# Re-ordering the attention stage of a decoder kernel around one unit's encoding: the next unit's first steps placed between this one's, one pass in place of two

## The chip, the cores and the metric

One core of one Trainium2 chip runs the whole kernel as one program. The metric is the device time of one execution in microseconds (us), as the median of several runs; the profile is of one further execution. Engines are named as in the profile: PE (TensorE), DVE (VectorE), ACT (ScalarE), POOL (GpSimd), SP (the queue that issues the DMAs).

## What is computed

Two decoder layers on `x` of shape (2, 1024, 256). Layer 0 is a state-space mixer, a cross attention and a quantized feed-forward. Layer 1 begins with self attention with a contextual position encoding, which is the stage that the change touches; cross attention and a feed-forward follow. Per batch entry and head (2 x 16 = 32 heads, 1024 rows, head width 64) that stage is:

```python
G = sigmoid(sim)                                   # sim = q k^T
P = flip(cumsum(flip(G)))                          # position of each key, counted in gates
P = minimum(P, 63)
E = einsum('bnc,ct->bnt', q, pos_emb)              # 64 values per query row
w = P - floor(P)
cope = w * take_along_axis(E, ceil(P)) + (1 - w) * take_along_axis(E, floor(P))
out = softmax(sim + cope) @ v
```

## The kernel before, in words

The program has four parts one after another: constants, layer 0, attention (`build_attention`), layer 1's rest. Attention works in units: a unit is one head and half of its rows, that is four tiles of 128 query rows (`UT = 4`), so 64 units. Keys are stored in reverse order, so the running sum of gates begins at column 0.

Encoding a unit (`encode`, L1880). Only the first 256 keys (`WB`) are gated: by then the sum of gates has nearly always reached its cap of 63, and all later keys have the same encoding, 0 relative to it. PE makes the scores for the gates (`gate_scores`) and the 64-entry table of slopes (`make_table`). ACT turns scores into gates by tanh and a copy (`gate`) and reads the table out (`read_table`). DVE sums the gates by four scans (L1887) into `posn`, offset by 64, so that the top 16 bits of the float hold the exponent and seven bits of mantissa: six of the floor and one of the fraction. It takes the floor out with a shift and a mask (L1897, `floors16`). To fetch the slope that belongs to each floor, a butterfly of six levels runs: at each level, from 5 down to 0, ACT first copies the lower half everywhere (`lay`, L1809) and DVE then overwrites it where a bit is set (`pick`, L1914). The bit masks of levels 5 and 4 are made by DVE (`lift` L1905, `bit` L1909), of levels 3 to 1 by 14 ACT instructions (`lift_by_scalar`, L1797) and one DVE mask; level 0 uses `odd` (L1937). The slopes times the steps of the floor (`steps16`, L1917, and L1945) are summed by four more scans (L1948) into `cope`, and L1951 gives `slants`, the part with the fraction, which PE adds to the scores.

Attending to a unit. For each of the four tiles PE computes the 1024 scores (`attend`) and adds slants (`take_slants`), DVE adds `cope` and takes the row maximum (`logits_of`, L2050), ACT takes the exponential (L1814), PE transposes (`turn`, L1670), ACT copies (`turned`, L1821), and PE multiplies by v (`apply`, L1683). `finish` (L2056, L2059) divides by the row sum and SP stores.

Each engine has its own instruction list, written out by hand; semaphores order them between engines. On DVE `link(x)` issues an instruction and waits until it is complete, `link.tick(x)` only counts it, and `link.sync()` waits for all that were counted. The list of DVE encodes unit n + 1 while it attends to unit n: `logits_of(n, 0)` to `logits_of(n, 3)` stand in the encoding at `between(0)` to `between(3)` (L1899, L1924, L1932, L1939). `cope` has two buffers for that, everything else of an encoding one.

Where a row has not reached the cap after 256 keys, `extra` follows the encoding: `count_low` on PE adds up flags of such rows, DVE reduces them to one number (L1927), every engine loads it into a register and branches. The taken branch encodes 64 further keys (`encode_more`, L1970) and, if needed, more blocks. The branch not taken only adds to semaphores.

The 64 units run as two passes of a loop (`Fori`) of 32 units each. Between passes all engines meet (`end_of_pass`, L102), and POOL clears the semaphores. Each unit encodes the next one, so the last unit of each pass encodes the unit after it, and the last of all encodes a unit that is not used: 65 encodings. SP loads the q, k and v of a head four heads ahead, and at the end reloads the first four.

## Time and profile before

| | us |
|---|---|
| median of 3 runs (lowest, highest) | 3029.48 (3026.05, 3036.71) |
| the profiled execution, its own time | 3030.25 |
| its span, first to last instruction | 3028.3 |
| DVE busy in the span | 2334.5 (77%) |
| PE busy | 2389.3 (79%) |
| ACT busy | 1817.9 (60%) |
| attention, first encoding scan to the first DMA of the next part | 760.09 to 2602.41 |

The page's averages cover parts with different limits. The attention stage takes 1842 us of the 3028, and it has to be read by itself.

### The profile page before, as it was taken

The numbers are of one execution on the slowest core, as the hardware profiler recorded it, in microseconds if no ns is written. First come the engines' busy times: TensorE is split into PE (matmuls) and PEld (weight loads), VectorE is DVE, ScalarE is ACT, GpSimd is POOL, SyncE is SP. The second block draws the span as 40 slices with busy tenths as digits, with TensorE's granted clock in tenths as the row PEclk, the third lists the DMA queues.
The fourth block names the chain that finished last, engine by engine and source line by source line (L and its number), as shares of the span: only waits on it lengthen the run. The fifth ranks groups of instructions, "written<-read, shape, count | busy, mean of one in ns | idle before, by whom it ended". The sixth has DMA issues, their size and how long they took to land. (4 is left out here: it accounts for less than half of the span.)

```text
span 3028.3 us, 45874 instructions
## 1 busy us (share of the span) xinstructions
PE 2389.3 (79%) x17428; PEld 1690.0 (56%) x17428; DVE 2334.5 (77%) x3832; ACT 1817.9 (60%) x3118; POOL 226.0 (7%) x143
## 2 busy tenths in 40 slices
PE   6899999984586778668888677888868856699998
PEld 5777777762354555445555455555535534466765
DVE  3555555554899999999999799999999999255454
ACT  2444445541687788668888688888868857222111
POOL 0000000002011001011001001111101100000000
PEclk9999999996799899889999899999989988799999
DMA  4022222224212112112111112121211211623120
GB/s 135 5 60 63 63 63 63 64 60 102 44 36 40 28 41 37 26 26 49 28 41 37 27 41 37 26 49 28 49 26 28 49 26 28 164 67 96 53 82 7
DMA packets 297806, 150.81 MB, mean 50 GB/s; under 512 B 200257, under 2 KB 289474, under 8 KB 297154
## 3 DMA queue, kind: packets, MB, share of 16 engines
q1 hardware_dynamic: 297410, 146.05, 20.6%
q8 instruction: 185, 3.03, 0.4%
q14 instruction: 211, 1.73, 0.2%
HBM read 99.88 MB, written 46.14 MB: 48 GB/s over the span
## 5 line engine op out<-in xcount | busy, mean ns | idle before, releaser
L1589 PE MATMUL banks_at<-at_k,at_q 128*128 128x512 bf16 (+2 forms) x3126 | 563.0, 318 | 128.2 <-DVE at_minus_top L2050 126.5
L1589 PEld LDWEIGHTS banks_at<-at_k,at_q 128*128 128x128 bf16 x3126 | 246.0, 101 | 306.8 <-DVE at_minus_top L2050 138.0
L1809 ACT COPY at_routed<-at_routed 128x1024 f32<-128x1024 f32 x325 | 339.1, 1043 | 122.9 <-DVE at_routed L1914 117.1
L1683 PEld LDWEIGHTS banks_at<-at_probs_t,at_v 128*64 128x64 f32 x4096 | 218.3, 136 | 276.3 <-ACT at_probs_t L1821 206.9
L1683 PE MATMUL banks_at<-at_probs_t,at_v 128*64 128x128 f32 x4096 | 280.2, 279 | 113.5 <-ACT at_probs_t L1821 113.5
L1914 DVE COPY_PREDICATED at_routed<-at_lifted,at_routed 128x1024 f32<-128x1024 int16 x260 | 343.2, 1320 | 20.2 <-ACT at_routed L1809 17.1
L1659 PE MATMUL banks_at<-at_slants,keep_ident 128*128 128x256 f32 x514 | 279.6, 633 | 71.7 <-DVE at_slants L1951 71.7
L2050 DVE CUSTOM_DVE_ANT_0 at_logits<-banks_at,at_cope 128x1024 f32<-128x1024 f32 x256 | 311.0, 1215 | 2.2
L1569 POOL MEMSET at_cope<- 128x3072 f32 x65 | 173.2, 2664 | 1631.9 <-DVE at_minus_top L2050 1557.1
L1814 ACT ACTIVATE at_logits<-at_logits,at_minus_top 128x1024 f32<-128x1024 f32 x256 | 292.5, 1143 | 4.0
L1670 PE MATMUL banks_at<-keep_ident,at_logits 128*128 128x128 f32 x2048 | 294.2, 290 | 0.0
L1797 ACT ACTIVATE at_lifted<-at_floors 128x128 int16<-128x128 int16 (+2 forms) x910 | 271.2, 373 | 32.5 <-DVE at_floors L1897 32.5
L1821 ACT COPY at_probs_t<-banks_at 128x1024 f32<-128x1024 f32 x256 | 258.1, 1008 | 44.3 <-PE banks_at L1670 44.3
L1670 PEld LDWEIGHTS banks_at<-keep_ident,at_logits 128*128 128x128 f32 x2048 | 243.1, 149 | 62.7 <-issue 48.3
L1887 DVE TENSOR_TENSOR_SCAN at_posn<-at_gates,at_cap 128x256 f32<-128x256 f32 x260 | 158.3, 672 | 40.0 <-issue 16.8
L1948 DVE TENSOR_TENSOR_SCAN at_cope<-at_one,at_slopes,at_passed 128x256 f32<-128x256 f32 x260 | 174.2, 732 | 2.3
L1659 PEld LDWEIGHTS banks_at<-at_slants,keep_ident 128*128 128x128 f32 x514 | 101.1, 207 | 120.9 <-DVE at_slants L1951 87.5
L1809 ACT COPY at_routed<-at_slopes 128x1024 f32<-128x1024 f32 x65 | 68.1, 1048 | 122.9 <-DVEq L1954 101.5
L1618 PE MATMUL banks_at<-at_low,at_one 128*1 128x4 f32 x130 | 12.4, 166 | 149.4 <-DVE at_low L1894 149.4
L1909 DVE TENSOR_SCALAR at_lifted<-at_lifted 128x1024 int16<-128x1024 int16 (+1 forms) x195 | 116.3, 596 | 2.3
L959 ACT ACTIVATE l_lmat<-banks_l,l_minus_cum 128x128 f32<-128x128 f32 x256 | 72.7, 371 | 62.2 <-PE banks_l L673 62.2
L1618 PEld LDWEIGHTS banks_at<-at_low,at_one 128*1 128x1 f32 x130 | 7.3, 80 | 163.1 <-issue 142.8
(313 smaller groups left out, 4144.9 us busy)
## 6 DMA issues: line engine op xcount, KB each, us to landing
at_k<-scratch_k SPq DMA_DIRECT2D x36, 384.0 KB, 5.1
scratch_q<-l_q SPq DMA_DIRECT2D x16, 768.0 KB, 5.9
scratch_k<-l_k SPq DMA_DIRECT2D x16, 768.0 KB, 5.2
l_w<-in_L_ffn_w SPq DMA_DIRECT2D x16, 704.0 KB, 5.9
at_q<-scratch_q SPq DMA_DIRECT2D x72, 128.0 KB, 3.0
at_q<-scratch_q SPq DMA_DIRECT2D x36, 256.0 KB, 3.9
at_k<-scratch_k SPq DMA_DIRECT2D x36, 256.0 KB, 5.8
at_v<-scratch_v SPq DMA_DIRECT2D x36, 256.0 KB, 6.0
```

The costliest lines, as they stand in the source:

```text
L1569: nc.gpsimd.memset(cope[:, m % 2, :, WB:S], 0.0).then_inc(sig["filled"], 1)
L1589: last = nc.tensor.matmul(out, q[:, slot, tile, query_part, :], keys(key_part), start=(step == 0), stop=(step == len(PRODUCTS) - 1))
L1659: nc.tensor.matmul(bank[:, 2, 0:WB], ident[:], slants[:, m % 2, :, t], start=False, stop=False)
L1670: last = nc.tensor.transpose(bank[:, 4 + m // 4, (m % 4) * P:(m % 4 + 1) * P], logits[:, done % 2, m * P:(m + 1) * P], ident[:])
L1683: last = nc.tensor.matmul(bank[half:half + DH, 6, t * P:(t + 1) * P], v[:, slot, m, :], probs_t[:, done % 2, m * P:(m + 1) * P], start=(m ...
L1797: last = nc.scalar.activation(windows[:, :, r, :], starts[:, :, r, :], ACT.Copy, scale=scale, bias=scale * (h - 1 - r))
L1809: nc.scalar.copy(out, lower).then_inc(sig["laid"], 1)
L1814: nc.scalar.activation(logits[:, done % 2, :], logits[:, done % 2, :], ACT.Exp, scale=-1.0, bias=minus_top[:, n % 2, t:t + 1], accum_out=t ...
L1821: nc.scalar.copy(probs_t[:, done % 2, :], bank[:, 4:6, :].rearrange("p n c -> p (n c)")).then_inc(sig["turned_out"], 1)
L1914: nc.vector.copy_predicated(out, mask_of(level), upper).then_inc(sig["picked"], 1)
L1948: link.tick(nc.vector.tensor_tensor_scan(cope[:, m % 2, t, 0:WB], ones, passed[:, :, t], slope_rows[:, KNOTS - 1, t:t + 1], ALU.mult, ALU. ...
L2050: nc.vector.tensor_tensor_reduce(logits[:, done % 2, :], bank[:, 2:4, :].rearrange("p n c -> p (n c)"), cope[:, n % 2, t, :], -1.0, 3.0e38 ...
```

## The change

- DVE, ACT and PE get new lists. The first steps of unit n + 2 (scans, lifts of levels 5 and 4, bit of level 4) stand between the levels of unit n + 1's butterfly, and the four `logits_of(n, t)` stand between them too. `posn`, `floors16` and `lifted` get two buffers, `cope` has one. Most waits of DVE on its own instructions now name the instruction that is needed (`link.until(count)`) and stand some instructions after it.
- `floors16` is made by ACT (`floors`): a copy of the top 16 bits minus a constant, which gives the floor doubled plus the first bit of the fraction. Masks and lifts are doubled to suit. `odd` becomes a shift and a mask. A step of the floor is found as unequal parities in place of a difference.
- One pass of 64 units, written out, with no loop, no meeting in the middle, and no encoding or loads beyond the last unit.
- `slants` is made before the four `cope` scans, and `gate_scores` is placed early in PE's unit.
- In `encode_more` the mask of a level is one add and one mask without a wait each, in place of a copy, an add and a mask with a wait after each. Blocks 3 and 4 no longer have a branch of their own.

```diff
-HEADS = 16
+HEADS = 32
-        posn = sb("posn", [P, WB, UT])
+        posn = sb("posn", [P, 2, WB, UT])
-        floors16 = sb("floors16", [P, WB, UT], I16)
+        floors16 = sb("floors16", [P, 2, WB, UT], I16)
-        lifted = sb("lifted", [P, LEVELS - 1, WB, UT], I16)
+        lifted = sb("lifted", [P, 2, LEVELS - 1, WB, UT], I16)
-        cope = sb("cope", [P, 2, UT, S])
+        cope = sb("cope", [P, UT, S])
...
+            def floors(m):
+                act.wait_ge(sig["scanned"], UT * (m + 1))
+                words = flat(posn[:, m % 2]).bitcast(I16).rearrange("p (n two) -> p n two", two=2)[:, :, 1]
+                nc.scalar.activation(flat(floors16[:, m % 2]), words, ACT.Copy, scale=1.0,
+                                     bias=-float(OFFSET_WORD)).then_inc(sig["floors16"], 1)
...
+            def step_between(halved):
+                link.until(halved)
+                return link.tick(nc.vector.tensor_tensor(steps16[:, 1:WB, :], odd[:, 1:WB, :], odd[:, 0:WB - 1, :],
+                                                         ALU.not_equal))
...
+            def parity(m):
+                return link.tick(nc.vector.tensor_scalar(odd[:], floors16[:, m % 2], 1, 1, ALU.logical_shift_right,
+                                                         ALU.bitwise_and))
...
# the list of PE
+            for n in range(count):
+                more, gates_more = n + 1 < count, n + 2 < count
+                if gates_more:
+                    gate_scores(n + 2)
+                attend(n, 1)
+                take_slants(n, 1)
+                if more:
+                    count_low(n + 1)
+                if n:
+                    fold_halves(n - 1)
+                if gates_more:
+                    make_table(n + 2)
+                turn(n, 0)
+                attend(n, 2)
+                take_slants(n, 2)
+                turn(n, 1)
+                attend(n, 3)
+                take_slants(n, 3)
+                apply(n, 0)
+                turn(n, 2)
+                if more:
+                    attend(n + 1, 0)
+                apply(n, 1)
+                turn(n, 3)
+                if more:
+                    take_slants(n + 1, 0)
+                apply(n, 2)
+                apply(n, 3)
...
# the list of ACT for unit n, m = n + 1, h = n + 2 (conditions for the last units left out)
+                lay(m, 5), lift_by_scalar(m, 1), halves_out(n - 1), lay(m, 4), exponential(n, 0),
+                gate_tanh(h), lay(m, 3), gate(h), turned(n, 0), exponential(n, 1), lay(m, 2),
+                floors(h), turned(n, 1), lay(m, 1), exponential(n, 2), read_table(h), lay(m, 0),
+                gate_ahead(h), exponential(n, 3), turned(n, 2), lift_by_scalar(h, 3),
+                lift_by_scalar(h, 2), turned(n, 3), extra(m)
# the list of DVE for unit n, in the same way
+                bit(m, 5), logits_of(n, 0), pick(m, 5), parity(m), mark_low(m), fraction(m),
+                bit(m, 3 to 1), pick(m, 4), invert(n - 1), raise_flag(m), logits_of(n, 1),
+                finish(n - 1), pick(m, 3), scan(h), logits_of(n, 2), pick(m, 2), step_between(m),
+                lift(h, 4), lift(h, 5), pick(m, 1), bit(h, 4), logits_of(n, 3), pick(m, 0),
+                pass_first(m), pass_steps(m), slant(m), encode(m), extra(m)
...
# in encode_more
-                    link(nc.vector.tensor_copy(windows, starts))
-                    link(nc.vector.tensor_tensor(lifted[:, level - 1, every, :], lifted[:, level - 1, every, :],
-                                                 lifts[:, level - 1, every, :], ALU.add))
-                    link(nc.vector.tensor_scalar(lifted[:, level - 1, every, :], lifted[:, level - 1, every, :],
-                                                 1 << level, None, ALU.bitwise_and))
+                    more.tick(nc.vector.tensor_tensor(windows, starts, lifts[:, level - 1, every, :].rearrange(
+                        "p (i r) t -> p i r t", r=1 << level), ALU.add))
...
+                    more.tick(nc.vector.tensor_scalar(lifted_m[:, level - 1, every, :], lifted_m[:, level - 1, every, :],
+                                                      2 << level, None, ALU.bitwise_and))
```

## Rows read from the trace of the kernel before

**Rows 1.** Page, busy time of each engine over the span.
```profile
PE 2389.3 (79%) x17428; PEld 1690.0 (56%) x17428; DVE 2334.5 (77%) x3832; ACT 1817.9 (60%) x3118; POOL 226.0 (7%) x143
```

**Rows 2.** Busy time by stretches: two whole units, then 2 us inside the first.
```profile
core 0: us, PE busy (x) PEld busy (x) DVE busy (x) ACT busy (x) POOL busy (x), PEclk, DMA share, GB/s
1598.10:1624.28 26.18, 21.67 (x174) 14.57 (x174) 25.48 (x39) 21.88 (x39) 2.67 (x1) 0.93 0.03 7
1624.28:1650.50 26.22, 20.61 (x174) 13.49 (x175) 25.55 (x39) 22.13 (x39) 2.67 (x1) 1.00 0.35 67
...
1600.10:1602.10 2.00, 0.44 (x8) 0.12 (x3) 1.89 (x4) 1.30 (x5) 0.00 (x0) 1.00 0.03 8
...
1604.10:1606.10 2.00, 2.00 (x9) 1.47 (x8) 1.93 (x4) 1.35 (x6) 0.00 (x0) 0.50 0.00 0
```

**Rows 3.** DVE's timeline of one unit: start us, duration us, line, [idle before].
```profile
839.77 2.42 DVE L1887 TENSOR_TENSOR_SCAN at_posn<-at_gates,at_cap 128x256 f32<-128x256 f32 x4
842.38 0.69 DVE L1897 TENSOR_SCALAR at_floors<-at_posn 128x1024 int16<-128x1024 int16 x1
842.99 1.22 DVE L2050 CUSTOM_DVE_ANT_0 at_logits<-banks_at,at_cope 128x1024 f32<-128x1024 f32 x1
...
844.73 0.68 DVE L1917 TENSOR_TENSOR at_steps<-at_floors 128x1020 int16<-128x1020 int16 x1
845.33 0.68 DVE L1905 TENSOR_TENSOR at_lifted<-at_floors,at_lifts 128x1024 int16<-128x1024 int16 x1
846.05 0.43 DVE L1909 TENSOR_SCALAR at_lifted<-at_lifted 128x1024 int16<-128x1024 int16 x1
846.51 1.33 DVE L1914 COPY_PREDICATED at_routed<-at_lifted,at_slopes 128x1024 f32<-128x1024 int16 x1
...
856.38 0.42 DVE L1937 TENSOR_SCALAR at_odd<-at_floors 128x1024 int16<-128x1024 int16 x1
857.01 1.31 DVE L1914 COPY_PREDICATED at_routed<-at_lifted,at_routed 128x1024 f32<-128x1024 int16 x1 [0.21 <-ACT at_routed L1809]
...
860.90 1.22 DVE L1945 TENSOR_TENSOR at_passed<-at_steps,at_routed 128x1020 f32<-128x1020 int16 x1
862.16 2.68 DVE L1948 TENSOR_TENSOR_SCAN at_cope<-at_one,at_slopes,at_passed 128x256 f32<-128x256 f32 x4
864.75 1.20 DVE L1951 SCALAR_TENSOR_TENSOR at_slants<-at_frac,at_routed 128x1024 f32<-128x1024 f32 x1
865.92 2.44 DVE L1887 TENSOR_TENSOR_SCAN at_posn<-at_gates,at_cap 128x256 f32<-128x256 f32 x4
```

**Rows 4.** DVE's timeline at the ends of the two passes, and SP's after it.
```profile
787.12 2.44 DVE L1887 TENSOR_TENSOR_SCAN at_posn<-at_gates,at_cap 128x256 f32<-128x256 f32 x4 [2.50 <-POOLq L110]
...
1676.92 0.18 DVE L2056 RECIPROCAL at_inv<-at_total 128x4 f32<-128x4 f32 x1
...
1694.06 2.44 DVE L1887 TENSOR_TENSOR_SCAN at_posn<-at_gates,at_cap 128x256 f32<-128x256 f32 x4 [12.43 <-issue]
...
2590.71 0.42 DVE L2059 TENSOR_TENSOR at_out<-banks_at,at_inv 128x256 f32<-128x256 f32 x1 [4.10 <-PE banks_at L1693]
2602.41 0.39 SPq L2182 DMA_DIRECT2D l_wq_t<-in_L_w_q_t  x1
```

**Rows 5.** ACT's groups by line and form in the unit from 1598.10.
```profile
L1809 ACT COPY at_routed<-at_routed 128x1024 f32<-128x1024 f32 x5 | 5.2, 1044 | 1.9 <-DVE at_routed L1914 1.8
...
L1797 ACT ACTIVATE at_lifted<-at_floors 128x512 int16<-128x512 int16 x2 | 1.1, 619 | 0.0
```

**Rows 6.** DVE's timeline around one taken extra block, in it its level masks.
```profile
969.43 1.20 DVE L1951 SCALAR_TENSOR_TENSOR at_slants<-at_frac,at_routed 128x1024 f32<-128x1024 f32 x1
...
973.47 0.22 DVE L2017 COPY at_lifted<-at_floors 128x256 int16<-128x256 int16 x1
...
977.70 0.15 DVE L2024 TENSOR_REDUCE at_flags<-banks_at 1x1 int32<-1x4 f32 x1
...
986.83 2.44 DVE L1887 TENSOR_TENSOR_SCAN at_posn<-at_gates,at_cap 128x256 f32<-128x256 f32 x4 [1.71 <-DVEq L1510]
```

More of the change, by code:

```diff
@@ L1436, in build_attention @@
         count = HEADS * per_head
[L1437 removed]
+        units = [(n // per_head % SLOTS, n % per_head) for n in range(count)]
         READY = 2 + LEVELS - 1
[L1439 removed]
         turns = HEADS // SLOTS
@@ new lines, in _ @@
+            extra(0)
+            for n in range(count):
+                more, gates_more = n + 1 < count, n + 2 < count
[25 more added lines that the diff above has]
+                apply(n, 3)
+                if more:
+                    extra(n + 1)
@@ L1843, in _ @@
[L1843 to L1873 removed]
+            gate_tanh(0)
@@ new lines, in _ @@
+            gate(0)
+            read_table(0)
+            gate_ahead(0)
+            lay(0, 5)
+            read_table(1)
+            gate_ahead(1)
+            floors(0)
+            lift_by_scalar(0, 3)
+            lift_by_scalar(0, 2)
+            lift_by_scalar(0, 1)
+            lay(0, 4)
+            gate_tanh(1)
+            gate(1)
+            lay(0, 3)
+            lay(0, 2)
+            floors(1)
+            lay(0, 1)
+            lay(0, 0)
+            lift_by_scalar(1, 3)
+            lift_by_scalar(1, 2)
@@ new lines, in _ @@
+            extra(0)
+            for n in range(count):
+                m, h = n + 1, n + 2
+                more, gates_more = m < count, h < count
+                if more:
+                    lay(m, 5)
+                    lift_by_scalar(m, 1)
+                if n:
+                    halves_out(n - 1)
+                if more:
+                    lay(m, 4)
+                exponential(n, 0)
+                if gates_more:
+                    gate_tanh(h)
+                if more:
+                    lay(m, 3)
+                if gates_more:
+                    gate(h)
+                turned(n, 0)
+                exponential(n, 1)
+                if more:
+                    lay(m, 2)
+                if gates_more:
+                    floors(h)
+                turned(n, 1)
+                if more:
+                    lay(m, 1)
+                exponential(n, 2)
+                if gates_more:
+                    read_table(h)
+                if more:
+                    lay(m, 0)
+                if gates_more:
+                    gate_ahead(h)
+                exponential(n, 3)
+                turned(n, 2)
+                if gates_more:
+                    lift_by_scalar(h, 3)
+                    lift_by_scalar(h, 2)
+                turned(n, 3)
+                if more:
+                    extra(m)
@@ L2080, in _ @@
             dve.wait_ge(ready, READY)
[L2081 to L2088 removed]
+            scan(0)
+            mark_low(0)
+            lifted4 = lift(0, 4)
@@ new lines, in _ @@
+            stepped = step_between(halved)
+            link.until(bit3)
+            pick(0, 3)
+            scan(1)
+            pick(0, 2)
+            pass_first(0)
+            pick(0, 1)
+            lifted4 = lift(1, 4)
+            lift(1, 5)
+            pick(0, 0)
+            link.until(lifted4)
+            bit4 = bit(1, slice(3, 4), 2 << 4)
+            passed_all = pass_steps(0, stepped)
+            slant(0, cut)
+            encoded = encode(0, passed_all)
+            extra(0)
```

572 lines of the change are left out of this document (277 added, 295 removed).

## The prediction

> **What bounds the kernel now.** The page comes first: PE 79% and DVE 77% busy over the span [rows 1]. These are means over four parts, so they name no bound for attention. Next the timeline of DVE, to find the period of a unit: the scans L1887 start at 839.77 and again at 865.92, 26.15 us apart [rows 3], and two later units take 26.18 and 26.22 [rows 2]. Then the busy time in exactly those two stretches: DVE 25.48 and 25.55 of 26.2, ACT about 22, PE 20.61 at full clock and 21.67 where the granted clock averaged 0.93 [rows 2]. The reader is to see that DVE has no idle worth the name, while ACT has some 4 us and PE 4.5 to 5.6 us per unit. The waits of PE on L2050 and of ACT on L1914 are waits for a full DVE, so they cost nothing by themselves. A unit gets shorter only by what leaves DVE's list, or by DVE's own small gaps.
>
> Those gaps are in the spacing of DVE's instructions, not in its idle time. An add that nobody waits for gives way after 0.60 (844.73 to 845.33). The same add followed by a wait for it gives way after 0.72 (845.33 to 846.05), and the mask behind it after 0.46 (846.05 to 846.51) for a duration of 0.43 [rows 3]. Durations of neighbours overlap by 0.08 to 0.11, and a wait on one's own result takes the overlap away and adds 0.03. So a wait costs 0.12 us though the trace shows both engines' time as busy.
>
> Outside the units: pass one runs from 787.12 to 1676.92, that is 889.8 us for 32 units. 32 x 26.17 is 837.4, and 52.4 is over. Pass two runs from 1694.06 to 2586.6 (2590.71 less its 4.10 of waiting), 55.1 over [rows 4]. That is the taken extra blocks: one that I can see whole puts 986.83 - 969.43 - 1.17 = 16.2 us between two units [rows 6], so the 107.5 us are about six of them with their aftermath. Between the passes lie 17.1 us (1676.92 to 1694.06), at the start 2.50 for the first meeting, and from the last DVE instruction to the next part's first DMA 11.7 us [rows 4].
>
> **The change, part by part, for one unit of DVE.**
>
> Removed: L1897 goes to ACT: 842.38 to 842.99, -0.61 [rows 3].
>
> Waits on its own results: by the code there are about ten in a unit (after the fourth scan, after each of three masks and the second lift, after the reciprocal, before pick 0, after pick 0, after L1945's product, and around logits 3). Ten at 0.12 are 1.2. The shown wait for ACT's lay before a pick (0.21 at 857.01, with 0.08 of lost overlap) is another 0.3 [rows 3]. In the new list an independent instruction stands between nearly every pair. Pick 0 to `pass_steps` keeps one, 0.07. From 26.15 this leaves 26.15 - 0.61 - 1.5 + 0.07 = 24.1. As a check, I added up the bare spacings of the new list: six picks at 1.21 to 1.24, four logits at 1.14, eight scans (2.33 and 2.60), slants and product 1.14 each, the rest 4.6; it gives 24.05.
>
> Changed in kind: `step_between` compares int16 in place of subtracting it. No row shows a compare of this shape. Bounds: the subtraction's 0.68 (L1917), and the full-length 1.22 of L1945, which reads one f32 [rows 3]. I take 0.68, since all operands are int16 as there; the other end is +0.54. `parity` does two operations where L1937 did one in 0.42. The nearest two-operation row is L1897 at 0.69, but it reads every other word [rows 3]. I take 0.42; the other end is +0.27.
>
> Branch of `extra`: before, its wait, register load and jump lie behind the 1.20 us of L1951, and the next scan follows after 1.17 (864.75 to 865.92), so nothing is seen of them [rows 3]. At the end of a taken block the same kind of sequence stands uncovered and costs 1.71 [rows 6]. In the new list four scans of 0.65 stand ahead of it (a quarter of 2.60), so one or two of them cover it, 0.65 to 1.3. Left over is 0 to 1.06. I take 0.25, because 1.17 was cover enough before.
>
> ACT gets `floors`, 1024 elements: 1.05 as L1809 (1044 ns), against 619 ns for 512 elements of L1797 [rows 5]. Its work then is 22.35 + 0.2 of bubbles at least in a unit of 24.1. I laid its new list by hand against DVE's. The six lays end 0.3 to 1.1 before the pick that needs them; `gate(h)` ends 0.7 before `scan(h)`, `floors(h)` 1.8 before its lift. ACT's spare time falls from 4.1 to 1.7 us a unit. It stays covered by DVE, barely; if that cover is gone, every tenth on ACT is a tenth on the unit. PE: scores for logits 1 and 2 are ready about 1.1 and 0.7 before DVE asks, slants for the next unit 1.5 before. PE's clock was at 0.50 at 1604.10 after PE had been busy 0.44 of 2 us at 1600.10 [rows 2]; such a stretch doubles some 2 us of its work and can eat these margins. For both I add 0.1.
>
> Together u = 24.1 + 0.25 + 0.1 = 24.45.
>
> **The cost of the parts around the units.** Start of the loop: the 2.50 of the meeting goes; the head of unit 1 (2.33 + 1.20 + 0.34 = 3.9) goes into places where DVE waits for ACT's levels. Loop start 784.9 instead of 787.12. There are 63 units with encoding, one of them without the head of a following one (-3.9). The last unit only attends: PE's and ACT's chain sets it. PE's 20.6 less gates, table and folding is about 17, with 2.5 for the last fold and division: 19.5 (12 to 26). Extra blocks: five masks took 973.47 to 977.70 = 4.23 [rows 6]. Ten small instructions at 0.21 and 0.15 without waits are 1.9, so -2.3 each, 6 x 2.3 = 14: 107.5 - 14 = 93.5. The gap between passes is gone. The end: the four-ahead reloads no longer stand between the last store and the next part; 11.7 becomes about 5.7 (2.7 to 11.7).
>
> Sum: 784.9 + 63 x 24.45 (1540.4) - 3.9 + 19.5 + 93.5 + 5.7 = 2440.1 for the next part's first DMA, against 2602.41. That is 162.3 off the profiled execution's 3030.25, so 2868; the median of the runs lies 0.8 lower, so 2867. Of the 162, about 108 come from the units (63 x 1.7), 17 from the middle, 14 from extra blocks, 23 from start and end.
>
> **Rivals.**
>
> 1. *ACT or PE becomes the bound, or the branch shows.* For: the slack of ACT is 1.7 in 24.1, its order is fixed, and one late copy delays a pick. Against: on paper every deadline is kept. A unit of 25.0 to 26.0 gives 2902 to 2965, middle 2925. What is late next in this case is the pick behind a lay; idle time of DVE before L1914 would tell.
>
> 2. *Waits on one's own result cost nothing.* Then only -0.61 stays and u = 25.9: 2958. Against: 0.60 and 0.72 for the same add [rows 3].
> The Trainium skill, "VectorE: DVE Perf Modes", section "The DRAIN you can't avoid", says that eight copies with a semaphore after each took as long as eight with one at the end, so that instructions should be made fewer, not semaphores. By that rule this rival holds; this trace speaks against it by 0.12 us a wait.
>
> 3. *The int16 operations of the parities run at full length.* +0.54 + 0.27 per unit, 63 x 0.81 = 51: 2918.
>
> 4. *Slower: PE's clock falls.* PE is busy 1.06 us longer at 0.93 than at 1.00 [rows 2], 0.15 per hundredth. The change breaks even at u = 24.45 + 162.3 / 63 = 27.0, which PE reaches when its mean clock in attention falls to about 0.57, near the 0.50 shown at 1604.10. Against: its list gets denser, not emptier, and the low stretch came after idle time. That would give 3035 and more.
>
> **Chances.** Forecast (u 24.05 to 24.9, 2842 to 2895) 0.62; rival 1 0.20; rival 2 0.05; rival 3 0.06; rival 4 0.03; better than 2842 0.04. A measurement of this kernel tells about 0.3% (9 us) from no change. Faster by more: 0.96; within: 0.01; slower: 0.03. The range leaves out rival 2, rival 4, the worse half of rival 1 and the best few: 2836 to 2925.
>
> **What would show each step.** In the profile after: DVE's period 24.4 in plain units, with mean durations as before; L1897's counterpart on ACT at 1.05; the compare at 0.68 and the parity at 0.42; lift to mask without 0.12; no idle before picks; idle of 0 to 0.5 before the mask that opens a unit (the branch); ACT idle below 2 us a unit; extra blocks at 14 to 15.5; no hole near the middle; POOL's memset x64. I am wrong if DVE shows idle time before picks or logits in every unit, or if its durations grow.

## The result and the profile after

The changed kernel takes 2835.48 us, the median of four runs (2830.85 to 2842.21), against 3029.01 for the kernel before, measured beside it. The ratio is 0.9359, 95% interval 0.9333 to 0.9386: 194 us less. The forecast was 2867, with a range of 2836 to 2925. The direction and the mechanism held; the gain was 32 us larger than forecast, and the median lies just below the range, among the outcomes "better than 2842" to which the forecast gave a chance of 0.04. Timed again later, beside another kernel, the changed one took 2838.52 (2835.91 to 2845.15, five runs; ratio 0.9374).

The profiled run took 2837.6 us. Busy time over its span of 2835.9, which answers to [rows 1]:

```profile
PE 2378.5 (84%) x17314; PEld 1654.8 (58%) x17346; DVE 2204.3 (78%) x3710; ACT 1849.0 (65%) x3152; POOL 223.4 (8%) x142
```

The shares have hardly moved. What has moved shows only in the stretches. Two whole units of the changed kernel, cut from one first logits to the next, in the columns of [rows 2]:

```profile
1406.05:1430.02 23.97, 20.98 (x178) 13.35 (x176) 23.91 (x38) 22.77 (x40) 2.67 (x1) 1.00 0.38 73
1430.02:1454.00 23.98, 21.00 (x178) 13.37 (x176) 23.92 (x39) 22.76 (x40) 2.67 (x1) 1.00 0.03 8
```

A unit takes 23.97 us where it took 26.2. DVE is busy for 23.91 of them, ACT for 22.77, and PE for 21.0 with a granted clock of 1.00. That clock holds in all 55 plain units; before, 28 of the 55 had 0.93 or 0.94, at next to no cost: their mean period is 26.23, that of the 27 at 1.00 is 26.18. DVE's own timeline of the first of these units, which answers to [rows 3]:

```profile
1405.73 0.41 DVE L1934 TENSOR_SCALAR at_lifted<-at_lifted 128x1024 int16<-128x1024 int16 x1
1406.05 1.22 DVE L2083 CUSTOM_DVE_ANT_0 at_logits<-banks_at,at_cope 128x1024 f32<-128x1024 f32 x1
...
1408.39 0.42 DVE L1957 TENSOR_SCALAR at_odd<-at_floors 128x1024 int16<-128x1024 int16 x1
...
1418.93 0.66 DVE L1948 TENSOR_TENSOR at_steps<-at_odd 128x1020 int16<-128x1020 int16 x1
1419.52 1.28 DVE L1930 TENSOR_TENSOR at_lifted<-at_floors,at_lifts 128x1024 int16<-128x1024 int16 x2
1420.72 1.32 DVE L1940 COPY_PREDICATED at_routed<-at_lifted,at_routed 128x1024 f32<-128x1024 int16 x1
1421.94 0.40 DVE L1934 TENSOR_SCALAR at_lifted<-at_lifted 128x1024 int16<-128x1024 int16 x1
1422.27 1.21 DVE L2083 CUSTOM_DVE_ANT_0 at_logits<-banks_at,at_cope 128x1024 f32<-128x1024 f32 x1
...
1423.42 1.32 DVE L1940 COPY_PREDICATED at_routed<-at_odd,at_routed 128x1024 f32<-128x1024 int16 x1
1424.64 0.14 DVE L1961 TENSOR_TENSOR at_passed<-at_odd,at_slopes 128x4 f32<-128x4 int16 x1
1424.84 1.22 DVE L1967 TENSOR_TENSOR at_passed<-at_steps,at_routed 128x1020 f32<-128x1020 int16 x1
1425.98 1.22 DVE L1972 SCALAR_TENSOR_TENSOR at_slants<-at_frac,at_routed 128x1024 f32<-128x1024 f32 x1
1427.12 2.67 DVE L1978 TENSOR_TENSOR_SCAN at_cope<-at_one,at_slopes,at_passed 128x256 f32<-128x256 f32 x4
1429.71 0.40 DVE L1934 TENSOR_SCALAR at_lifted<-at_lifted 128x1024 int16<-128x1024 int16 x1
1430.02 1.22 DVE L2083 CUSTOM_DVE_ANT_0 at_logits<-banks_at,at_cope 128x1024 f32<-128x1024 f32 x1
```

The reader is to look at the starts, not the durations. The two lifts give way after 0.60 each (1419.52 to 1420.72), and the mask after 0.33 (1421.94 to 1422.27), as neighbours do that don't wait for each other. The scans are followed by the next unit's first mask after 2.59 (1427.12 to 1429.71), though the register load and the branch of `extra` stand between them. The compare takes 0.66 and the parity 0.42. Added up by starts, the unit is: six picks 7.24, four logits 4.55, eight scans 4.94, product and slants 2.28, all the rest 4.96, together 23.97.

ACT's groups in the same unit, with the floors it has taken over (columns as in [rows 5]):

```profile
L1822 ACT COPY at_routed<-at_routed 128x1024 f32<-128x1024 f32 x5 | 5.2, 1043 | 1.1 <-DVE at_routed L1940 1.0
L1800 ACT ACTIVATE at_floors<-at_posn 128x1024 int16<-128x1024 int16 x1 | 1.1, 1057 | 0.0
```

DVE's and SP's timelines around the units, which answer to [rows 4] and [rows 6]: the first scan, the first mask of the loop, the scans before an extra block and the mask behind it, the last product and the next part's first DMA:

```profile
754.34 2.44 DVE L1919 TENSOR_TENSOR_SCAN at_posn<-at_gates,at_cap 128x256 f32<-128x256 f32 x4 [5.11 <-ACT at_gates L1773]
...
781.32 0.40 DVE L1934 TENSOR_SCALAR at_lifted<-at_lifted 128x1024 int16<-128x1024 int16 x1
...
946.86 2.67 DVE L1978 TENSOR_TENSOR_SCAN at_cope<-at_one,at_slopes,at_passed 128x256 f32<-128x256 f32 x4
...
963.22 0.43 DVE L1934 TENSOR_SCALAR at_lifted<-at_lifted 128x1024 int16<-128x1024 int16 x1 [1.61 <-DVEq L1513]
...
2407.59 0.42 DVE L2096 TENSOR_TENSOR at_out<-banks_at,at_inv 128x256 f32<-128x256 f32 x1 [5.97 <-PE banks_at L1695]
...
2410.91 0.38 SPq L2295 DMA_DIRECT2D l_wq_t<-in_L_w_q_t  x1
```

The next part starts at 2410.91, where 2440.1 was forecast and 2602.41 was measured before.

### The profile page after: what moved, and what is told of

Read it like the earlier page. It is cut to its first block and busy times, and to the rows that moved or that the text cites. A ratio compares the mean times of both kernels' runs of the same rounds, so it can differ in the third digit from the quotient of the medians.

```text
span 2835.9 us, 45059 instructions
## 1 busy us (share of the span) xinstructions
PE 2378.5 (84%) x17314; PEld 1654.8 (58%) x17346; DVE 2204.3 (78%) x3710; ACT 1849.0 (65%) x3152; POOL 223.4 (8%) x142
## 3 DMA queue, kind: packets, MB, share of 16 engines
q14 instruction: 178, 1.46, 0.2%
## 5 line engine op out<-in xcount | busy, mean ns | idle before, releaser
L1940 DVE COPY_PREDICATED at_routed<-at_lifted,at_routed 128x1024 f32<-128x1024 int16 x256 | 334.2, 1305 | 2.5 <-ACT at_routed L1822 2.4
L1672 PE MATMUL banks_at<-keep_ident,at_logits 128*128 128x128 f32 x2048 | 278.9, 280 | 6.6 <-ACT at_probs_t L1834 0.5
L1672 PEld LDWEIGHTS banks_at<-keep_ident,at_logits 128*128 128x128 f32 x2048 | 222.0, 142 | 80.5 <-ACT at_logits L1827 66.8
L1685 PE MATMUL banks_at<-at_probs_t,at_v 128*64 128x128 f32 x4096 | 267.5, 278 | 0.1
L1809 ACT ACTIVATE at_lifted<-at_floors 128x128 int16<-128x128 int16 (+2 forms) x896 | 261.0, 376 | 0.0
L1661 PEld LDWEIGHTS banks_at<-at_slants,keep_ident 128*128 128x128 f32 x512 | 94.0, 193 | 87.2 <-DVE at_slants L1972 58.2
L2417 PE MATMUL banks_l<-l_ffn_ht,l_w 128*128 128x256 f32 (+1 forms) x384 | 90.6, 391 | 4.1 <-ACT l_ffn_ht L2511 4.1
L2502 ACT ACTIVATE l_probs<-l_probs 128x1024 f32<-128x1024 f32 x16 | 16.9, 1058 | 106.0 <-DVE l_probs L2592 106.0
```

Source lines behind the costliest of these rows:

```text
L1661: nc.tensor.matmul(bank[:, 2, 0:WB], ident[:], slants[:, n % 2, :, t], start=False, stop=False)
L1672: last = nc.tensor.transpose(bank[:, 4 + m // 4, (m % 4) * P:(m % 4 + 1) * P], logits[:, done % 2, m * P:(m + 1) * P], ident[:])
L1685: last = nc.tensor.matmul(bank[half:half + DH, 6, t * P:(t + 1) * P], v[:, slot, m, :], probs_t[:, done % 2, m * P:(m + 1) * P], start=(m ...
L1809: last = nc.scalar.activation(windows[:, :, r, :], starts[:, :, r, :], ACT.Copy, scale=scale, bias=2 * scale * (h - 1 - r))
L1940: nc.vector.copy_predicated(out, mask_of(m, level), upper).then_inc(sig["picked"], 1)
L2417: last = nc.tensor.matmul(bank[0:rows, first + f // 2, (f % 2) * 256:(f % 2 + 1) * 256], w[:, c % 2, k, f * P:f * P + rows], ffn_ht[:, :, ...
```

## The experiments

Five of the first seven test one term each in the changed kernel; one puts a single edit into the kernel before; one tries a better order. The five after them follow what the better order brought up. The unit's period is given each time as the distance between two starts of the slants, the first, the last and the six with extra blocks left out. The changed kernel's 55 of them have a mean of 24.04; most lie between 23.96 and 24.05, some at 24.1 to 24.4. Three parts of the change were not run alone: the masks of the extra blocks, the early `gate_scores`, and the end of the stage.

**Waits on one's own result, put back.**

```diff
+            def settle(instruction):
+                counted = link.tick(instruction)
+                link.sync()
+                return counted
...
-                return link.tick(nc.vector.tensor_tensor(
+                return settle(nc.vector.tensor_tensor(
```

(the same in `bit`, `step_between`, `fraction`, `parity`, `pass_first`, `pass_steps` and `invert`)

> The changed kernel with a wait of VectorE for its own result put back behind each of the two lifts, the three bit steps, the compare, the parity, the fraction, the two steps of the passes and the reciprocal: 11 waits a unit, of which about ten were not there. Theory (each such wait costs about 0.12 us, the next instruction starts that much later, and VectorE is the bound of the unit): the unit goes from 23.97 to 25.2 us, the run from 2835 to about 2912 (+1.2 us x 63). Rival (such a wait is free, VectorE drains between instructions anyway, as the Trainium skill, VectorE: DVE Perf Modes, section The DRAIN you can't avoid, has it): the unit stays at 23.97, the run at 2835 within 5.

Measured: 2928.83 us (ratio 0.9675, 0.9652 to 0.9697), 93 more than the changed kernel. The units go in two sizes, 25.33 and about 26.1. DVE's timeline from the third logits to behind the two lifts, to be laid beside 1418.93 to 1420.72 above:

```profile
1422.88 1.23 DVE L2088 CUSTOM_DVE_ANT_0 at_logits<-banks_at,at_cope 128x1024 f32<-128x1024 f32 x1 [0.67 <-PE banks_at L1580]
...
1425.24 0.68 DVE L1953 TENSOR_TENSOR at_steps<-at_odd 128x1020 int16<-128x1020 int16 x1
1425.95 1.42 DVE L1935 TENSOR_TENSOR at_lifted<-at_floors,at_lifts 128x1024 int16<-128x1024 int16 x2
1427.40 1.32 DVE L1945 COPY_PREDICATED at_routed<-at_lifted,at_routed 128x1024 f32<-128x1024 int16 x1
```

PE's timeline before that wait of DVE:

```profile
1417.29 0.80 PE L1580 MATMUL banks_at<-at_pos,at_q 128*128 128x64 bf16 x12 [1.15 <-DVE at_flags L1949]
...
1418.55 1.95 PE L1672 MATMUL banks_at<-keep_ident,at_logits 128*128 128x128 f32 x8
```

The two lifts now take 1.45 of the list instead of 1.20, the compare 0.71 instead of 0.59. In the undisturbed units 11 waits cost 25.33 - 23.97 = 1.36 us, 0.124 each in the mean. That is the forecast's 0.12. By their spacings ten of them cost 0.11 to 0.13, and the one behind `pass_first`, where a wait stood already, 0.04. The larger units, 18 of the 55 plain ones, have a wait on top: PE stands 1.15 us for the flag, which now comes late, the granted clock over the next 3 us is 0.50, its eight transposes then take 1.95 us where they take 1.07 in the changed kernel, the scores for the third logits are late, and DVE stands for the 0.67 shown. So the theory holds with its size a little low (2912 expected), and the rival is gone. The rule cited in the forecast from the Trainium skill, "VectorE: DVE Perf Modes", section "The DRAIN you can't avoid", that the semaphore costs nothing extra, would leave this run at 2835; the measurement decides, and here the waits cost 93 us, with what follows from them.

**Floors on DVE again.**

```diff
+            def floors_here(m):
+                dve.wait_ge(sig["scanned"], UT * (m + 1))
+                words = flat(posn[:, m % 2]).bitcast(I16).rearrange("p (n two) -> p n two", two=2)[:, :, 1]
+                nc.vector.tensor_scalar(flat(floors16[:, m % 2]), words, 2 * KNOTS - 1, None,
+                                        ALU.bitwise_and).then_inc(sig["floors16"], 1)
...
                 logits_of(n, 2)
+                if gates_more:
+                    floors_here(h)
```

(and `floors` is taken out of ACT's list)

> The changed kernel with the floors taken on VectorE again (one bitwise and on int16, behind the third logits of the unit) in place of ScalarE's copy. Theory (VectorE alone bounds the unit, and takes what is put on it): the unit grows by the instruction's spacing, 0.6 us, to 24.57, the run to about 2873 (+38). Rival (ScalarE, 22.8 of 23.97 busy, shares in the bound, so that freeing 1.06 us of it pays something back): +0.2 to +0.4 us a unit, 2848 to 2860.

Measured: 2870.05 us (0.947, 0.9442 to 0.9498), units 24.63 in the mean, +0.59, as the theory had it. Freeing ACT of 1.06 us returned nothing: with ACT at 21.74 of 24.57, DVE is as full as before:

```profile
1406.00:1430.57 24.57, 21.78 (x174) 13.87 (x173) 24.51 (x40) 21.74 (x39) 2.66 (x1) 0.93 0.08 19
```

**A copy more on ACT.**

```diff
                 if gates_more:
                     floors(h)
+                    nc.scalar.activation(flat(spare[:]), words, ACT.Copy, scale=1.0, bias=-float(OFFSET_WORD))
```

> The changed kernel with one more copy of the size of the floors on ScalarE in each unit (0.96 to 1.06 us, its result read by nobody), just behind the floors. Theory (VectorE is the bound and ScalarE keeps about 1.2 us of slack a unit, 22.8 of 23.97 busy): the unit grows by at most 0.2 us, the run is at 2835 to 2850. Rival (ScalarE and VectorE are coupled, each wait of the one for the other is passed on): the unit grows by about the whole copy, the run is at 2890 to 2900.

Measured: 2843.94 us (0.9386, 0.9363 to 0.9409), within 9 us of the changed kernel; units 24.07 in the mean, +0.03. ACT is then busy for 23.37 of 24.00 us and still sets nothing; the theory holds:

```profile
1406.05:1430.05 24.00, 21.03 (x176) 13.36 (x174) 23.94 (x38) 23.37 (x41) 2.66 (x2) 1.00 0.39 73
```

So ACT's half of the 0.1 that the forecast added for the coupling of the engines was not there. For PE's half, the changed kernel's profile shows no idle time of DVE before logits in any plain unit.

**No register load and no branch.**

```diff
             def extra(m):
...
+                return
                 extra_blocks(...)
```

(on PE and ACT; PE's wait for the gates of the extra blocks goes too; on DVE the call is left out and the count of `encoded` is kept)

> The changed kernel without the blocks behind a branch: TensorE, ScalarE and VectorE neither load the flag's register nor branch at the end of a unit, and the six extra blocks that run on this data are left out. Leaves out: the encoding's further positions of units that need them. Theory (the branch is hidden behind instructions still in the engine's queue): the unit stays at 23.97 us, and the run loses the six extra blocks alone, about 98 us, to 2738. Rival (part of the branch shows in each unit, as the forecast had it, 0.25 us): the unit is at about 23.7, the run at about 2722.

Measured: 2741.19 us (0.9047, 0.9028 to 0.9066), 94 less than the changed kernel. All 61 intervals but two lie between 23.94 and 24.00, mean 23.97: the changed kernel's common value, without its scatter to 24.4. The same stretch as in the changed kernel looks the same:

```profile
1406.05:1430.02 23.97, 20.91 (x175) 13.34 (x176) 23.91 (x38) 22.74 (x40) 2.66 (x1) 1.00 0.38 72
```

So branch and register load, with whatever the extra blocks leave behind in other units, cost at most 0.07 us a unit in the mean (24.04 against 23.97): nothing in many units, a few tenths in some. Of the forecast's 0.25 little was there. By the theory 98 us were to go and 94 went, branch included.

The trace also has the steps of DVE's sequencer, which takes the instructions in order and runs ahead of the engine. Its register load in the changed kernel and in the kernel before (count: duration in ns, first and last start in us):

```profile
L1502 DVEq TENSOR_LOAD <-at_flags x1: 303/303/303, 1426.1 to 1426.1; - x1
```

```profile
L1502 DVEq TENSOR_LOAD <-at_flags x1: 303/303/303, 862.2 to 862.2; - x1
```

In the changed kernel the load begins 0.1 behind the start of the slants and 3.6 before the mask at 1429.71; so the load and the branch lie under the slants and all four scans. In the kernel before it began 3.7 before the next unit's scan at 865.92 [rows 3], and not behind L1951. From the start of the branch to the sequencer's next step pass 2.7 to 3.1 us in 33 of the 55 plain units and mostly 0.5, at most 1.4, in the others (mean unit 24.06 and 24.01). So the sequence is covered, but with next to nothing to spare where it is long. What makes the difference is not shown.

**Slants behind the scans.**

```diff
                     passed_all = pass_steps(m, stepped)
-                    slant(m, cut)
                     encoded = encode(m, passed_all)
+                    slant(m, cut)
```

> The changed kernel with the slants behind the four scans of the encoding, as the kernel before had them. They are what TensorE waits for to lay the encoding's rest, ahead of the next unit's first logits. Theory (the four scans, 2.6 us, move the slants behind the time by which TensorE's work can still be done ahead of the first logits, which wait 1.2 us more): the unit grows by about 1.2 us, the run is at about 2910. Rival (TensorE, 20.98 of 23.97 busy, has the time): the unit stays, the run is at 2835 within 5.

Measured: 3010.34 us (0.9941, 0.992 to 0.9961), 175 more than the changed kernel, more than twice the theory's price. Units take 27.17, +3.2. PE's timeline from the slants to the table, here and, below it, in the changed kernel:

```profile
1492.50 1.15 PE L1661 MATMUL banks_at<-at_slants,keep_ident 128*128 128x256 f32 x2 [3.07 <-DVE at_slants L1972]
...
1493.95 3.44 PE L1685 MATMUL banks_at<-at_probs_t,at_v 128*64 128x128 f32 x32
1497.32 2.56 PE L1580 MATMUL banks_at<-at_k,at_q 128*128 128x256 bf16 x17
```

```profile
1427.25 1.15 PE L1661 MATMUL banks_at<-at_slants,keep_ident 128*128 128x256 f32 x2 [0.38 <-DVE at_slants L1972]
...
1428.55 1.98 PE L1685 MATMUL banks_at<-at_probs_t,at_v 128*64 128x128 f32 x32
```

The same 32 matmuls take 3.44 us instead of 1.98. The granted clock in that stretch (the last number but two) was 0.53 here, where the changed kernel had 1.00:

```profile
1494.00:1497.20 3.20, 3.20 (x33) 3.15 (x32) 3.15 (x6) 0.00 (x0) 0.00 (x0) 0.53 0.00 0
```

```profile
1428.60:1430.50 1.90, 1.90 (x33) 1.66 (x32) 1.90 (x4) 1.90 (x3) 0.00 (x0) 1.00 0.00 0
```

So the order costs twice. PE stands for 3.07 us instead of 0.38, and the next matmuls run near the lower of the clock's two levels, 1.2 GHz. DVE then waits three times: in the unit from 1492 it is 1.27 before the first logits, 0.65 before a pick, 0.77 before the flag, 2.7 together of the 3.2. The theory had only the first of these. The other two, 1.42 together, are about what the 32 matmuls took longer, 1.46. The unit is past the 27.0 that the forecast's fourth rival named as the point where nothing is gained, and the run is only about 20 us below the kernel before; the mean clock in the unit is 0.94, not 0.57: a wait and a short stretch at the lower clock do it together. A low clock by itself need cost nothing: with the floors on DVE it was 0.59 from 1414 to 1418, in a unit of 24.57 in which DVE was busy for 24.51. The kernel before had its slants behind the scans too, but there the next unit's scans and floors, 3.2 us (839.77 to 842.99), stood between them and the logits that need them [rows 3].

**The kernel before in one pass.**

```diff
-HEADS = 16
+HEADS = 32
```

> The kernel before with one edit, HEADS = 32 in place of 16: one pass over all 64 units, no second filling of the pipeline and no turn of the loop between. Theory (the parts of the change add up, and this one is worth what the gap between the two passes shows, less one unit's period that runs in its place): faster by about 17 us, to 3012. Rival (the gap is hidden or the loop's second turn costs only its branch): within 5 us of 3029.

Measured: 3003.92 us (0.9911, 0.9888 to 0.9934), 20 to 34 us less, where the theory had 17; the rival is out. The profile shows the theory's part: of the intervals between slants, the one over the gap was 43.73 and is now a plain 26.1, 17.6 less. The six intervals with extra blocks add up to 255.9 instead of 261.5, and the other 57 are shorter by 0.06 each. Of the 5.6 us of the blocks, 5.0 are DVE's wait behind them, which is 1.6 to 1.7 us or 3.4 to 4.1: the long one came behind three blocks before and behind one here. Why these last 9 us come with one pass is not shown.

**A better order that was not one.**

```diff
-                if gates_more:
-                    link.until(lifted4)
-                    bit4 = bit(h, slice(3, 4), 2 << 4)
+                if again:
+                    pass_first(m)
                 logits_of(n, 3)
                 if again:
                     pick(m, 0)
-                    pass_first(m)
+                if gates_more:
+                    link.until(lifted4)
+                    bit4 = bit(h, slice(3, 4), 2 << 4)
```

> The changed kernel with the first step of the passes put ahead of the fourth logits, and the next unit's fourth bit step behind the last pick, so that two instructions that wait for their own predecessor have another between them. Theory (each wait of an instruction for the one just ahead of it costs 0.12 us on the bound engine): the unit goes to 23.85, the run is 7 us faster than the changed kernel, 2828. Rival (the wait moves elsewhere, or the later bit step delays the next unit): within 2 us of 2835, or slower.

Measured: 2928.09 us (0.9664, 0.9647 to 0.9682), 93 us slower than the changed kernel. The theory missed by 100 us; its rival had allowed for "slower", with neither the size nor the cause. DVE's timeline shows one instruction out of line, and POOL's shows what ran then:

```profile
1435.14 1.34 DVE L1940 COPY_PREDICATED at_routed<-at_odd,at_routed 128x1024 f32<-128x1024 int16 x1
1436.38 1.83 DVE L1934 TENSOR_SCALAR at_lifted<-at_lifted 128x1024 int16<-128x1024 int16 x1
1438.13 1.20 DVE L1967 TENSOR_TENSOR at_passed<-at_steps,at_routed 128x1020 f32<-128x1020 int16 x1
```

```profile
1435.27 2.66 POOL L1568 MEMSET at_cope<- 128x3072 f32 x1 [23.09 <-DVE at_minus_top L2083]
```

The mask of 0.41 us takes 1.83, and so do all 62 of its kind that start beside a memset in this run (1.84 in the median). The memset ends at 1437.93, and the mask 0.28 later, at 1438.21: it stood until the memset was done. The profile puts such a stand into the duration and shows no idle time. The Trainium skill, "SBUF — State Buffer", section "Who interferes with whom", says that VectorE and GpSimd share a pair of ports as an exclusive lock, that tensor_scalar can enter a mode that needs it, and that the one which issues second blocks fully; by that rule the trace agrees. In the changed kernel the mask is done at 1422.34, ahead of the memset, which then lies beside a pick, a product and the slants; in none of the 64 units does one of these take longer than apart from a memset by more than 0.05 us:

```profile
1423.55 2.67 POOL L1568 MEMSET at_cope<- 128x3072 f32 x1 [21.30 <-DVE at_minus_top L2083]
```

Two runs tested this. The first leaves the mask where the changed kernel has it, and moves `pass_first` alone:

> The changed kernel with the first step of the passes ahead of the fourth logits, and the fourth bit step left where the changed kernel has it (the run with both moved was 93 us slower than the changed kernel). Theory (what cost there was the bit step alone: it ran 1.84 us in place of 0.42, until GpSimd's memset of 2.66 us was done, so that a bit step outside the memset is free): the unit goes from 23.97 to about 23.83 (the passes' second step no longer waits 0.14 us for the first), the run to about 2826. Rival (it is the first step of the passes that delays the logits or TensorE): the run is at 2900 or more.

Measured: 2845.46 us (0.9396, 0.9382 to 0.9411), where the theory had 2826. Of the 93 us 83 are gone, so these were the mask's. But the common unit is 24.04 instead of 23.83; the last pick and the passes' second step:

```profile
1409.12 1.32 DVE L1940 COPY_PREDICATED at_routed<-at_odd,at_routed 128x1024 f32<-128x1024 int16 x1
1410.55 1.22 DVE L1967 TENSOR_TENSOR at_passed<-at_steps,at_routed 128x1020 f32<-128x1020 int16 x1
```

They are 1.43 apart, for a duration of 1.32, as in the changed kernel (1423.42 to 1424.84, 1.42): `pass_steps` waits for the pick itself, and there `pass_first` had stood inside that wait for nothing. The move took work out of a wait, and the wait stayed; ahead of the fourth logits the same work costs 0.07, which is the growth of the unit.

The second keeps both moves and delays the memset instead:

```diff
                 if m:
                     pool.wait_ge(sig["logits"], UT * m)
+                    pool.wait_ge(sig["picked"], (m + 1) * LEVELS if m < count else m * LEVELS)
```

> The slow kernel of before with both steps moved (2928 us), and GpSimd's memset of the encoding's rest held until the last pick is done, so that the moved bit step starts ahead of it and the memset lies beside the passes, the slants and the scans. Theory (VectorE's bitwise step on int16 and the memset exclude each other, and of the two the later one waits): the bit step is back at 0.42 us, the unit at 23.8 to 24.0, the run at 2825 to 2840. Rival (the step is slow for another reason, as its place behind the predicated copy that writes the routed tile): it stays at 1.84, the run at 2928.

Measured: 2831.05 us (0.9343, 0.9323 to 0.9363), as the theory had it; the rival is out. Mask and memset, from DVE's and POOL's timelines:

```profile
1421.50 0.40 DVE L1935 TENSOR_SCALAR at_lifted<-at_lifted 128x1024 int16<-128x1024 int16 x1
1421.83 1.20 DVE L1968 TENSOR_TENSOR at_passed<-at_steps,at_routed 128x1020 f32<-128x1020 int16 x1
```

```profile
1421.72 2.81 POOL L1569 MEMSET at_cope<- 128x3072 f32 x1 [21.03 <-DVE at_routed L1941]
```

The mask is back at 0.40, and now the memset is longer, 2.81 for 2.66 (in the median of all 64, 2.79 for 2.67), about what was left of the mask when it began (1421.72 to 1421.90): the later of the two waits, whichever it is. The common unit is 23.84, 0.13 below the changed kernel's. This is the fastest of the kernels tried. Its interval overlaps that of the changed kernel, so that it beats it is shown by the unit's period and not by the times.

**The last product on ACT.** In addition to `pass_first` alone, ACT takes what `finish` did, as four copies with a scale, behind the second exponential:

```diff
+                for t in range(UT):
+                    last = nc.scalar.activation(out[:, n % 2, t, :], bank[:, 6, t * DH:(t + 1) * DH], ACT.Copy,
+                                                scale=inv[:, t:t + 1])
+                last.then_inc(sig["out"], 1)
```

(`finish` goes out of DVE's list, and `invert` waits there until the product of the unit before is done)

> The kernel with the first step of the passes early, and also the unit's last product (the attention's result by the inverse sum) as four copies with a scale on ScalarE in place of one product on VectorE. Theory (VectorE alone bounds the unit, and ScalarE took 0.96 us more a unit for 0.04 in an earlier run): VectorE loses 0.34 us, the unit goes to about 23.5, the run to about 2805. Rival (four small copies cost ScalarE 1.2 us or more, and TensorE waits for them ahead of its next product into that bank): the unit is above 23.9, the run above 2830.

Measured: 2831.75 us (0.9354, 0.9335 to 0.9373), where the theory had 2805. The common unit is 23.87, 0.17 below the run with `pass_first` alone, where 0.34 of DVE's list had gone. A pick now waits 0.13 for its lay, and that is most of what is missing. The four copies took ACT 0.92 us together, less than the rival's 1.2.

**Both together**, with the product behind the floors instead:

> All that paid, in one kernel: the memset behind the last pick with the fourth bit step between that pick and the passes' second step (23.84 us a unit), and the last product on ScalarE as four copies with a scale, this time behind the floors, so that ScalarE's copy for the second pick is not late (it was, by 0.13 us). Theory (VectorE is the bound, the two savings add): the unit at 23.5 us, the run at 2805 to 2812. Rival (ScalarE, at 23.2 of 23.5 us, or the wait for the product's bank on TensorE takes the gain): the unit at 23.8 or more, the run at 2825 or more.

> The changed kernel itself once more, beside the next one: 2835.5 within 6 us, its unit at 23.97 us; the first scan of the attention's part may differ by up to 9 us from profile to profile, since what goes before it did so in the profiles so far.

Measured: 2846.95 us for both moves (0.9391, 0.9373 to 0.9409) against 2838.52 for the changed kernel beside it, whose common unit was 23.97 again. The theory's 2805 to 2812 is out, and the numbers are the rival's; of its two causes the waits below speak for ACT. The two intervals of the times overlap; that both moves are slower is shown by the mean unit, 24.27 against 24.05. The common unit is 23.86, and 16 of the 55, every other one in long stretches, take 24.6 or more. One unit of both moves, DVE's wait in it, and ACT's:

```profile
1404.51:1428.40 23.89, 20.99 (x176) 13.39 (x176) 23.66 (x38) 23.18 (x44) 2.78 (x1) 1.00 0.08 18
```

```profile
1406.01 1.34 DVE L1954 COPY_PREDICATED at_routed<-at_odd,at_routed 128x1024 f32<-128x1024 int16 x1 [0.23 <-ACT at_routed L1823]
```

```profile
1415.23 1.04 ACT L1823 COPY at_routed<-at_routed 128x1024 f32<-128x1024 f32 x1 [0.71 <-DVE at_routed L1954]
```

DVE has fallen to 23.66 of 23.89 and waits for ACT before a pick, while ACT waits 0.71 for DVE before a lay. Neither is full, and each waits for the other once. It looks as if the chain of picks and lays through both engines sets the common unit in this order; that is read from the two waits, and no run tests it.

The units of 25 are the branch. DVE stands about 1 us before the mask that opens the unit:

```profile
1485.15 0.43 DVE L1948 TENSOR_SCALAR at_lifted<-at_lifted 128x1024 int16<-128x1024 int16 x1 [1.04 <-issue]
```

The steps of its sequencer in front of it:

```profile
L1503 DVEq COMPARE_BRANCH  x1: 63/63/63, 1481.2 to 1481.2; - x1
L1513 DVEq EVENT_SEMAPHORE  x4: 21/21/21, 1484.7 to 1485.0; - x4
```

From the branch to the next step pass 3.5 us, and the queued scans ended at 1484.1. In all the units of 24.6 or more, this stretch is 3.5 to 4.2, against 3.1 at most in the changed kernel's plain units. So the 0.25 that the forecast added for the branch was a real risk, and the change stays just inside the cover. Why the stretch is longer in this order is not shown.

## Why the forecast was right in kind and wrong in size

**What bounds the kernel: right.** DVE's list was the bound and still is. What was put on DVE came through in full (floors +0.59, waits +1.36), what was put on ACT came through at 0.03.

**The removal of L1897 and of the waits: right in kind, and slightly small.** 0.12 per wait was forecast and 0.124 measured. The forecast read its 0.12 from two rows that it called the same add; the one at 844.73 is the subtraction L1917 and the one at 845.33 the add L1905 [rows 3]. Both have a duration of 0.68, and the run with the waits put back bears the number out. The floors cost 1.057 on ACT, 1.05 forecast.

**The step that failed is the size of the unit, u = 24.45.** It was 23.97, and 62 units at 0.48 less are 29.8 us, nearly all of the 29.2 by which the sum was over. Of the 0.48, 0.35 are the two allowances added on top of the list: 0.25 for the branch, nothing in the common unit and at most 0.07 in the mean, and 0.1 for coupling, measured at none in the plain units. The remaining 0.13 is in the 24.1 itself. The check by bare spacings was added up wrongly: its terms as written (picks 7.3 to 7.4, logits 4.56, scans 4.93, slants and product 2.28, the rest 4.6) give 23.7, not 24.05. Measured are 7.24, 4.55, 4.94, 2.28 and 4.96, so every term but the rest was right, and the rest was 0.36 too small or, if 24.05 was the true sum, misprinted. For the branch, the forecast took the cover from the place in the list: 1.17 before, one or two scans after. The sequencer runs ahead, and the cover was 3.7 before and 3.6 after. That the branch would hardly show was right, but its reason, that it lies behind L1951, was not.

**Kinds of operation: right.** The compare took 0.66 (0.68 forecast), the parity 0.42 (0.42). Rival 3, full length, is out.

**The parts around the units.** Start of the loop 781.32 for 784.9. All of that, and more, lies ahead of it: the first scan came at 754.34 instead of 760.09, of which 4.6 arose in the part before attention, in code that no edit touches (DVE's first instruction of attention came at 736.27 for 740.87). Over all fourteen profiles this first scan starts between 750.16 and 760.18, so 10 us of any single profile's sum are of that kind; the forecast took its one value as fixed. From there to the start of the last unit but one (2365.48), 62 units at 23.97 leave 98.0 for the extra blocks and all scatter, for 93.5. Their six intervals between slants add up to 238.3, which is 94.1 over six plain means; the other 3.9 are 55 units at 0.07. That 94.1 meets 93.5 is in part luck. The forecast began from 107.5, which held scatter too: the same excess before was 104.3 (261.5 less six plain means of 26.20). One block that is seen whole is 963.22 - 946.86 - 2.60 = 13.8, 2.4 less than before, with 1.61 of it the wait behind the block, as the forecast's 2.3 had it. But only 10.2 came off in all, 1.7 each: behind three of the blocks DVE now waits 1.1 to 1.7 us for PE's scores, 4.4 together, which no block before shows. DVE's wait right behind a block is 1.6 three times and 3.3 to 3.9 the other three. The unit that has no further head took 1.5 more, the last unit 20.4 for 19.5, and the end 2.9 for 5.7. The terms: -3.6 - 29.8 + 4.5 + 1.5 + 0.9 - 2.8 = -29.3. The 2.3 us from there to the median lie behind attention (0.9) and in the profiled execution, which was longer than the median by 2.1 instead of 0.8.

**Rivals.** 1 did not come: no idle before picks or logits in plain units. 2 is refuted by the run with the waits put back. 4 did not come, and the place of the slants ahead of the scans is what kept it away: with that one step undone, 51 of the 55 plain units have a granted clock of 0.94 or less, and 175 of the 194 us are gone. The forecast gave the margin of the slants, 1.5 us, but did not name what it guards against.

**The range.** With the branch and the coupling at nothing the same sum gives 2867 - 63 x 0.35 = 2845, and the 10 us of swing in the parts ahead reach down to 2835. For the branch, nothing was in the bounds that the forecast had set itself (0 to 1.06); for the coupling it gave no bounds. The swing is not to be seen in one profile. A low end of 2836 had left no room for both.

## What to carry to other kernels

On a full engine, read the spacing of starts: a wait on one's own last result costs 0.12 us that no idle column shows, and an unrelated instruction in between takes it away, while one that is moved out of such a gap gains nothing. Add up the new list by measured spacings, term by term, and check the addition; allowances for waits that have a visible cover belong in the range, not in the value. For a branch, look up in the trace when its register load starts, not where it stands in the list. Before a bitwise tensor_scalar on int16 is moved, see what GpSimd runs at that time, and before a producer of TensorE's input is moved back, see how long TensorE will then stand.

## What the runs showed of the hardware

- A bitwise tensor_scalar on int16 and a GpSimd memset exclude each other: 0.41 became 1.83 us for the mask when the memset was first, and 2.66 became 2.81 for the memset when the mask was first. The stand is counted as duration. Predicated copies, products, slants and scans beside the same memset kept their durations, by the medians, within 0.04 us.
- After 3.07 us of standing still PE's granted clock was 0.53 over the next 3.2 us, and 32 matmuls took 3.44 instead of 1.98. After 0.38 us it stayed at 1.00. The length of one stand does not decide it alone: with the waits put back the clock was 0.50 behind a stand of 1.15 us (1417.29), and in the changed kernel it stayed at 1.00 behind another of 1.15 (1423.54).
- A register load and a branch cost VectorE at most 0.07 us a unit where the load began 3.6 us before the instruction that follows them; behind an extra block, where nothing is queued over them, 1.6 us or 3.3 to 3.9. Most of the difference lies between the branch and the sequencer's next step: 0.5 us, or 2.7 and more.
- ACT took a further copy of 0.96 us a unit for 0.03 us of time, up to 23.37 busy of 24.00.
